# Moving query copies and norm halves off VectorE, leaving more in PSUM, and loading the bias from reversed rows

### Which function is being tuned?

```python
xn = ln(x, g_norm)                                    # x: 8 x 512 x 512
q = (xn @ Wq).reshape(b, n, 16, 64).transpose(0, 2, 1, 3)
k, v = split(xn @ Wkv)                                # 64 each, shared by the heads
k, v = concat(null_k, k), concat(null_v, v)
q = l2norm(q) * q_scale;  k = l2norm(k) * k_scale
h = silu(ln(pos @ w0 + b0, g0)); h = silu(ln(h @ w1 + b1, g1)); h = h @ w2 + b2
bias[head, i, j] = h[i - j + n - 1, head]
sim = einsum('bhid,bjd->bhij', q, k) * 8 + concat(null_bias, bias)
sim = where(causal | ~mask, -big, sim)
out = einsum('bhij,bjd->bhid', softmax(sim), v)
x = x + ln(out.reshape(b, n, 1024) @ Wout, g_out)
```

### What was edited?

- The copy of the turned high query half into the second operand (qb) moves from VectorE to GpSimd.
- The high half of the inverse norms moves from VectorE to ScalarE, the low half to GpSimd; the factor RSCALE is put into the denominators by one more GpSimd product, and taken out again where the null weights are read.
- The clamp of the query norms moves from VectorE to GpSimd.
- ScalarE no longer copies the projected queries to SBUF; VectorE scales them from PSUM. The scaled outputs stay in the PSUM bank of pv, and the centred rows of the final layernorm stay in their bank; pv of a later pair waits for the low half (o_drained) where it waited for the scaled output (on_made).
- Keys, values and mask are written with the last token first, and the bias rows are made in the other direction with the masked part in front, so that a bias tile is read from the 16 rows with a step of one element per partition. The table in DRAM and its copies are gone.
- The order tables have new numbers.

```diff
-PV_RUNS = [[(0, 1, 2, 0), (3, 3, 2, 2)], [(2, 2, 2, 1), (7, 1, 1, 3)], [(5, 3, 2, 2)], [(9, 1, 1, 3)]]
+PV_RUNS = [[(0, 2, 2, 0), (5, 4, 2, 2)], [(1, 3, 2, 1), (8, 1, 1, 3)], [(3, 4, 2, 2)], [(6, 1, 1, 3)]]
...
-STORES_IN_RUN = {1: ((), (0, 1)), 2: ((), (3,)), 3: ((2,), ())}
+STORES_IN_RUN = {1: ((), (0, 1)), 2: ((), (3,)), 3: ((), (2,))}
...
-DN_AT = [12]
+DN_AT = [9]
...
-RR_AT = [20]
-PNAT_AT = [18]
-HI_AT = [7, 17]
-LO_AT = [5, 15]
+RR_AT = [19]
+PNAT_AT = [24]
+HI_AT = [7, 16]
+LO_AT = [5, 18]
+RH_AT = [22]
+RL_AT = [21]
 KT_AT = 14
-QB_AT = 10
+QB_AT = 6
...
-    table = nc.dram_tensor("bias_table", (H, P * RW), F32).ap()
     rows = nc.dram_tensor("bias_rows", (H, RW), F32).ap()
...
-            def copy_rows(pairs, done):
-
-                for p in pairs:
-                    sp.dma_start(table[2 * p:2 * p + 2, :].rearrange("a (p u) -> p a u", p=P),
-                                 bass.AP(rows.tensor, 2 * p * RW, [[0, P], [RW, 2], [1, RW]])).then_inc(done, 16)
 
             def load_bias(b, p):
 
+                wait(sp, rows_out, 16 if is_first(b) and p == 0 else 0)
...
-                src = bass.AP(table.tensor, 2 * p * P * RW + P - 1, [[RW - 1, P], [P * RW, 2], [1, N]])
+                src = bass.AP(rows.tensor, 2 * p * RW, [[1, P], [RW, 2], [1, N]])
                 sp.dma_start(tb[p % 2][:], src).then_inc(tb_in[p % 2], 16)
...
-                pe.matmul(o, qa[p % 2][:, h, rows], ka[:, 0:S_N[t]], start=True, stop=False)
-                pe.matmul(o, qb[p % 2][:, h, rows], kb[0:DH + 1, 0:S_N[t]], start=False, stop=True).then_inc(qk_ps, 1)
+                pe.matmul(o, qa[p % 2][:, h, rows], ka[:, N - S_N[t]:], start=True, stop=False)
+                pe.matmul(o, qb[p % 2][:, h, rows], kb[0:DH + 1, N - S_N[t]:], start=False, stop=True).then_inc(qk_ps, 1)
...
-                    wait(pe, on_made, at(b, PAIRS, p - OBANKS + 1))
+                    wait(pe, o_drained, at(b, PAIRS, p - OBANKS + 1))
...
-                    wait(act, qn_ready, n - 1)
-                    act.activation(qf[:, i % 2], rows, ACT.Copy).then_inc(done, 1)
...
-                            act.activation(ot_hi[:, i, :], rb[:], ACT.Copy).then_inc(oh_made, 1)
+                            act.activation(ot_hi[:, i, :], ps_ob[i % OBANKS][:], ACT.Copy).then_inc(oh_made, 1)
...
+            def high_norms(b, p):
+                act.wait_ge(rr_ready, at(b, PAIRS, p + 1))
+                turned(act, b, p, 0)
+                act.activation(rr_parts[:, 0], rr[:, 2 * p:2 * p + 2, :], ACT.Copy).then_inc(rhi_made, 1)
...
+                        pool.tensor_scalar(qssg[:, i % 2, :], qss[:, i % 2, :], 1e-24, None, ALU.max).then_inc(qssg_made, 1)
...
-                pool.tensor_tensor(den[:, s:s + 2, :], rs[:, s:s + 2, :], pn[:, s:s + 2, :], ALU.add).then_inc(den_ready, 1)
+                pool.tensor_tensor(den[:, s:s + 2, :], rs[:, s:s + 2, :], pn[:, s:s + 2, :], ALU.add).then_inc(sum_ready, 1)
+                pool.wait_ge(sum_ready, at(b, PAIRS, p + 1))
+                pool.tensor_tensor(den[:, s:s + 2, :], den[:, s:s + 2, :], shrink[:].rearrange("p (h t) -> p h t", h=2), ALU.mult
+                                   ).then_inc(den_ready, 1)
+
+            def low_norms(b, p):
+                pool.wait_ge(rhi_made, at(b, PAIRS, p + 1))
+                pool.tensor_tensor(rr_parts[:, 1], rr[:, 2 * p:2 * p + 2, :], rr_parts[:, 0], ALU.subtract).then_inc(parts_made, 1)
+
+            def copy_high_queries(b, p):
+                qa_turned(pool, b, p)
...
+                wait(pool, biased, at(b, 64, 8 * (p - 1)))
...
+                pool.tensor_copy(qb[p % 2][0:DH], qa[p % 2][0:DH]).then_inc(qb_ready, 1)
...
-                drained(dve, b, f"q{c}", i)
+                wait(dve, qn_ready, n - 1)
                 dve.wait_ge(rq_ready, n + 1)
-                dve.tensor_tensor(qf[:, i % 2], qf[:, i % 2],
-                                  rq[:, i % 2, :].unsqueeze(2).broadcast_to([P, HC, DH]), ALU.mult).then_inc(qf_ready, 1)
+                dve.tensor_tensor(qf[:, i % 2], bank[:, :].rearrange("p (h d) -> p h d", h=HC),
+                                  rq[:, i % 2, :].unsqueeze(2).broadcast_to([P, HC, DH]), ALU.mult).then_inc(done, 1)
...
-                dve.scalar_tensor_tensor(res[t % 2][:], og[:], crs[:, t % 2, :], res[t % 2][:], ALU.mult, ALU.add).then_inc(res_made, 1)
+                dve.scalar_tensor_tensor(res[t % 2][:], bank[:], crs[:, t % 2, :], res[t % 2][:], ALU.mult, ALU.add).then_inc(done, 1)
...
-                off = (T - 1 - t) * P
                 dve.tensor_tensor_reduce(pr[:, h, S_AT[t]:S_AT[t] + S_N[t]], ps_s[i % SBANKS][:, 0:S_N[t]],
-                                         tb[p % 2][:, h, off:off + S_N[t]], 1.0, nsn[:, t, 2 * p + h:2 * p + h + 1],
+                                         tb[p % 2][:, h, 0:S_N[t]], 1.0, nsn[:, t, 2 * p + h:2 * p + h + 1],
                                          ALU.add, ALU.min, mn[:, s, t:t + 1]).then_inc(biased, 1)
...
-                dve.tensor_tensor(rb[:], ps_ob[p % OBANKS][:], rb[:], ALU.mult).then_inc(on_made, 1)
+                dve.tensor_tensor(ps_ob[p % OBANKS][:], ps_ob[p % OBANKS][:], rb[:], ALU.mult).then_inc(on_made, 1)
...
-                turned(dve, b, p, 0)
-                wait_apart(rr_ready, at(b, PAIRS, p + 1))
-                dve.tensor_scalar(rr_parts[:, 0], rr[:, 2 * p:2 * p + 2, :], RSCALE, None, ALU.mult).then_inc(rhi_made, 1)
...
-                    if step == QB_AT and pair(b, p + 2)[0] is not None:
-
-                        qb_, qp = pair(b, p + 2)
-                        qa_turned(dve, qb_, qp)
-                        dve.tensor_copy(qb[qp % 2][0:DH], qa[qp % 2][0:DH]).then_inc(qb_ready, 1)
```

More of the change, by code:

```diff
@@ L65 @@
 FILL = {
[8 rows of a table removed]
[8 rows of a table added]
 }
-ROWS_IN_RUN = {0: (0, 1), 2: (2, 3), 1: ()}
+ROWS_IN_RUN = {0: (1,), 2: (2, 3), 1: (0,)}
 X_IN_RUN = {0: (0, 1), 1: (2, 3), 2: ()}
-STORES_IN_RUN = {1: ((), (0, 1)), 2: ((), (3,)), 3: ((2,), ())}
+STORES_IN_RUN = {1: ((), (0, 1)), 2: ((), (3,)), 3: ((), (2,))}
 EVICTS = {
-    0: [(6, -1, 6), (7, -1, 11)],
+    0: [(6, -1, 8), (7, -1, 13)],
     1: [],
     2: [],
[L84 to L88, removed]
+    3: [(0, 0, 0), (1, 0, 4)],
+    4: [(2, 0, 1)],
+    5: [(3, 0, 7)],
+    6: [(4, 0, 4)],
+    7: [(5, 0, 8)],
 }
@@ L93 @@
     'kv+': [-3],
-    'kvn': [2, 6],
+    'kvn': [-1, 4],
     'nn': [3],
@@ L97 @@
     'xt': [-7, -3, 5],
-    'c+': [3, 5],
-    'q0+': [2, 7, 10],
+    'c+': [2, 6],
+    'q0+': [3, 7, 9],
     'q1+': [2, 6, 8],
-    ('c+', 1): [-1, 5],
-    ('xt', 1): [-7, -5, 3],
-    ('q0+', 0): [2, 7, 11],
+    ('c+', 1): [0, 4],
+    ('xt', 1): [-8, -3, 5],
+    ('q0+', 0): [2, 7, 13],
     ('q0+', 1): [3, 7, 8],
-    ('c+', 3): [2, 4],
+    ('c+', 3): [2, 3],
+    ('q1+', 0): [1, 6, 8],
+    ('xt', 0): [-7, -2, 4],
+    ('q0+', 2): [4, 9, 14],
+    ('q1+', 1): [1, 3, 9],
+    ('q1+', 3): [2, 3, 8],
+    ('c+', 2): [2, 5],
 }
 ACT_STAGES = {
[L108 to L123, removed]
+    'kv+': [3],
+    'nul+': [0],
+    'kvn': [0],
+    'pnt': [-4],
+    'xt': [2],
+    'q0+': [-1, 7],
+    'q1+': [-1, 7],
+    'rn': [-1],
+    ('xt', 2): [2],
+    ('q0+', 2): [-2, 10],
+    ('xt', 3): [0],
+    ('q1+', 2): [0, 5],
+    ('xt', 0): [2],
+    ('rn', 0): [0],
+    ('rn', 5): [-3],
+    ('q1+', 1): [1, 6],
     ('q0+', 0): [0, 8],
+    ('rn', 6): [-1],
+    ('q1+', 3): [-1, 7],
 }
 POOL_STAGES = {
-    'kvn': [2],
+    'kvn': [-4],
     'xt': [-11],
[L129 to L135, removed]
+    'c+': [-2],
+    'q0+': [-1, 6],
+    'q1+': [-1, 4],
+    ('q0+', 0): [0, 11],
+    ('q1+', 0): [3, 20],
+    ('q1+', 1): [2, 14],
+    ('q0+', 2): [2, 11],
     ('c+', 1): [0],
     ('xt', 1): [-9],
-    ('q0+', 1): [-2, 8],
-    ('c+', 2): [0],
+    ('q0+', 1): [0, 7],
+    ('c+', 2): [-2],
 }
-DN_AT = [12]
+DN_AT = [9]
 PN_AT = [14]
 DEN_AT = [14]
-RR_AT = [20]
-PNAT_AT = [18]
-HI_AT = [7, 17]
-LO_AT = [5, 15]
+RR_AT = [19]
[4 more added lines that the diff above has]
+RL_AT = [21]
 KT_AT = 14
-QB_AT = 10
+QB_AT = 6
 OL_LAG = 1
@@ L295, in build @@
         half = sb("half", [P, H])
+        shrink = sb("shrink", [P, 2 * T])
         eps = sb("eps", [P, T])
@@ L356, in build @@
         rb = sb("rb", [P, N])
-        og = sb("og", [P, D])
-        ksq, kh = og[:, 0:T * DH].rearrange("p (t d) -> p t d", t=T), og[:, T * DH:].rearrange("p (t d) -> p t d", t=T)
+        ksq, kh = sb("ksq", [P, T, DH])[:], sb("kh", [P, T, DH])[:]
         nk_row, ks_row = rb[:, 0:DH], rb[:, DH:2 * DH]
@@ L404, in build @@
         h_turned = sem("h_turned"); h_drained = sem("h_drained"); h_mm = sem("h_mm"); tab_ps = sem("tab_ps"); tab_made = sem("tab_made")
-        tab_out = [sem("tab_out0"), sem("tab_out1"), sem("tab_out_mid"), sem("tab_out_rest")]; rows_out = sem("rows_out")
+        rows_out = sem("rows_out")
         passed = sem("passed"); sp_passed = sem("sp_passed")
@@ L595, in store @@
                 sp.wait_ge(weights, 1)
-                sp.wait_ge(res_made, at(b, T, t + 1))
```

(55 more changed lines are left out.)

12 lines of the change are left out of this document (3 added, 9 removed), and 16 rows, old and new, of the table FILL.

### What did one profiled run look like?

One profiled execution on the slowest core, in us unless ns is written; L12 is line 12 of the kernel. 1 busy time (PEld: TensorE's weight loads), 2 busy tenths in 40 slices (PEclk: granted clock), 3 DMA queues, 4 the chain that ended last, 5 costly groups with the idle time before them and its releaser, 6 DMA issues. The chain is left out here.

```text
span 1269.8 us, 21995 instructions
## 1 busy us (share of the span) xinstructions
PE 952.2 (75%) x5984; PEld 626.1 (49%) x5984; DVE 955.5 (75%) x2161; ACT 717.2 (56%) x1665; POOL 602.3 (47%) x679
## 2 busy tenths in 40 slices
PE   0647568688777888678777788778787788779668
PEld 0333245456554555456454555455554455556346
DVE  7454878896787777886888777977788776987753
ACT  4243656674666446664567546664567546674660
POOL 4123545564455435554465434554465444664440
PEclk9878768889888788888888798888887898889669
DMA  4104976566656566456555566466565656566761
GB/s 170 47 12 130 226 177 135 112 169 151 142 127 156 126 161 137 110 146 163 132 129 136 133 151 148 115 155 149 131 134 134 147 139 151 133 152 168 174 139 59
DMA packets 447290, 174.82 MB, mean 138 GB/s; under 512 B 413144, under 2 KB 413664, under 8 KB 447216
## 3 DMA queue, kind: packets, MB, share of 16 engines
q1 hardware_dynamic: 447216, 174.06, 57.0%
HBM read 62.80 MB, written 13.67 MB: 60 GB/s over the span
## 5 line engine op out<-in xcount | busy, mean ns | idle before, releaser
L1123 POOL TENSOR_TENSOR hl<-pr,hl 128x1280 f16<-128x1280 f32 x128 | 341.5, 2668 | 205.1 <-ACT hl L1035 204.8
L1005 ACT ACTIVATE pr<-pr,mn 128x512 f32<-128x512 f32 (+3 forms) x512 | 284.7, 558 | 266.9 <-DVE mn L1400 264.6
L1400 DVE CUSTOM_DVE_ANT_0 pr<-ps_s,tb,nsn 128x512 f32<-128x512 f32 (+3 forms) x512 | 267.5, 546 | 128.5 <-PE ps_s L779 100.5
L778 PE MATMUL ps_s<-ka,qa 128*128 128x512 f16 (+3 forms) x512 | 178.4, 353 | 218.2 <-DVE mn L1400 178.1
L778 PEld LDWEIGHTS ps_s<-ka,qa 128*128 128x128 f16 x512 | 52.6, 103 | 326.8 <-DVE mn L1400 201.9
L795 PE MATMUL ps_o<-pt,v 128*64 128x256 f16 (+1 forms) x2304 | 173.2, 305 | 4.8 <-issue 4.8
L779 PE MATMUL ps_s<-kb,qb 65*128 65x512 f16 (+3 forms) x512 | 175.5, 353 | 0.0
L1035 ACT ACTIVATE hl<-pr 128x1280 f16<-128x1280 f32 x128 | 161.4, 1261 | 1.4 <-DMA pt<-hl 0.7
L1055 POOL TENSOR_TENSOR rq<-qssg,half 128x8 f32<-128x8 f32 x64 | 105.7, 1652 | 109.1 <-DVE qssg L1331 109.1
L795 PEld LDWEIGHTS ps_o<-pt,v 128*64 128x64 f16 x2304 | 125.1, 131 | 56.2 <-issue 45.0
L716 PE MATMUL ps_g<-wq_hi,xt_hi 128*128 128x512 f32 x256 | 114.0, 446 | 0.0
(11 more groups left out here) (156 smaller groups left out, 1649.4 us busy)
## 6 DMA issues: line engine op xcount, KB each, us to landing
tb<-bias_table SPq DMA_DIRECT2D x64, 512.0 KB, 4.2
xs<-x SPq DMA_DIRECT2D x32, 256.0 KB, 3.4
res<-x SPq DMA_DIRECT2D x32, 256.0 KB, 3.6
out<-res SPq DMA_DIRECT2D x32, 256.0 KB, 2.3
bias_table<-bias_rows SPq DMA_DIRECT2D x8, 640.0 KB, 8.3
pt<-hl SPq DMA_TRANSPOSE x129, 4.2
pt<-L_cond_Wq SPq DMA_DIRECT2D x4, 512.0 KB, 5.6
pt<-L_cond_Wout SPq DMA_DIRECT2D x4, 512.0 KB, 3.4
```

What stands on the lines that cost most here:

```text
L778: pe.matmul(o, qa[p % 2][:, h, rows], ka[:, 0:S_N[t]], start=True, stop=False)
L1005: act.activation(e, e, ACT.Exp, bias=mn[:, s, t:t + 1], scale=-1.0, accum_out=rs[:, s, t:t + 1]).then_inc(exp_done, 1)
L1123: pool.tensor_tensor(hl[h][:, S_ALL:2 * S_ALL], pr[:, h, :], hl[h][:, 0:S_ALL], ALU.subtract).then_inc(pl_made, 1)
L1400: dve.tensor_tensor_reduce(pr[:, h, S_AT[t]:S_AT[t] + S_N[t]], ps_s[i % SBANKS][:, 0:S_N[t]], tb[p % 2][:, h, off:off + S_N[t]], 1.0, nsn[ ...
```

### What were the times without the change?

| what | value |
|---|---|
| median of 3 runs | 1268.84 us (1257.57 to 1269.52) |
| profiled execution | 1271.63 us, span 1269.8 us |
| mean granted TensorE clock | 0.843 |
| TensorE matmul busy | 952.2 us (75%) |
| VectorE busy | 955.5 us (75%) |
| ScalarE busy | 717.2 us (56%) |
| GpSimd busy | 602.3 us (47%) |
| DMA bytes | 174.82 MB, mean 138 GB/s |

### What was expected?

The prediction took the hand-over between TensorE and VectorE as the limit, neither engine's throughput alone. Its sum was 1268.8 - 104 (steady batches) - 8 (start) = 1157 us, range 1090 to 1220.

### Faster or slower?

Run time went down by 4.2%.

| | before | changed |
|---|---|---|
| median | 1263.2 us (four runs) | 1209.49 us (1206.95 to 1214.31) |
| ratio | | 0.9579, 95% interval 0.9508 to 0.9651 |
| span of the profiled execution | 1269.8 us | 1206.7 us |
| mean granted TensorE clock | 0.843 | 0.850 |
| VectorE busy | 955.5 us | 740.5 us |

A forecast was written before the change was run, and what follows sets the result against it.

The forecast's parts named there:

- The limit: Steady part: the TensorE-VectorE hand-over bounds; score matmuls idle 218.2 us, 178.1 until VectorE has taken an earlier score tile from PSUM.
- 13 reach the end: Steady batches: of 20.8 us a batch leaving VectorE, 13 shorten the kernel, the rest lost to TensorE's order; 104 us.
- What VectorE sheds: VectorE's stream: query copy (98.9 us) and high norm halves (67.2 us) leave it, 166.1 us; scaling and clamp counted as nothing.
- mostly wait for something: High norm halves on VectorE: 1050 ns for eight elements a partition is mostly waiting, which ScalarE and GpSimd now bear.
- The opening: Start of the kernel: one 8.3 us table copy leaves the path to the first bias load, gaining 8 us.
- loads from the same few KB: Bias loads: same bytes, now all from a few KB; even a slower load fits into a pair of 17.5 us.
- The way to the other side: GpSimd's copy delays its low halves, which feed the transposes: 134 us against 99 saved, about 1304 us; slower given 0.07.
- bounded at 2.1 us a pair: GpSimd's added query copy: at most 2.1 us a pair, 17 us on 71 us busy in a 140 us batch.

### Why the direction was right and half of the gain was missing

The forecast was 1157 us, between 1090 and 1220; the kernel took 1209.5 us, so the direction and the range held, and of the 112 us forecast 53.7 came.

The main cause of the 53.7 us is that the query copy, the norm halves and the clamp left VectorE. Put back there in the changed kernel, with all else kept but the copy's step, they take it to 1291.8 us, 82 us up. The change as a whole needs the new order too: with the old order tables it took 1351.8 us. The move by itself does not: made in the old order, with the copy ahead of GpSimd's low half, and with queries and centred rows left in SBUF as before, the move (together with the bias rows and the scaled outputs in PSUM) gives 1224.0 us, 41 us less than the kernel before. The new order, with queries and centred rows in PSUM, adds the rest, about 15 us by these medians; the intervals of the two ratios, 0.9508 to 0.9651 and 0.9625 to 0.9864, just overlap, so its size is loose.

- *The limit: TensorE waits until VectorE has taken scores out of PSUM.* Right. That wait fell from 178.1 to 75.0 us, and a batch from 141.8 to 133.5 us.
- *Of 20.8 us a batch taken from VectorE, 13 reach the end, 104 us in all.* This is the term that was mis-sized: the wait that VectorE's scores end fell by 103.1 us, but a batch by 8.3 us and not by 13. TensorE's idle time fell by only 51 us, since other waits appeared or grew: 20.8 us for the copy on GpSimd (none before), 14.6 us in the batches for query tiles that stay in their bank (none before), 11.7 against 6.2 us for centred rows, 9.1 us for the low halves of x (none before) and 29.9 against 23.8 us for x tiles from VectorE. The sum had counted nothing for these. Holding the banks is dearest in the old order, 69 us (1293.0 against 1224.0 us); with the new tables 14.6 and 11.7 us of waits are left of it. That 103.1 is so near to 104 is luck: no row stood behind the 13, and VectorE's busy time fell by 215.0 us, not by 166.1, the low norm halves (36.2 us) and the clamp (24.3 us) having left it too.
- *What VectorE sheds is what its rows show, 98.9 us for the copy.* Wrong as an account. A copy takes 0.41 us when GpSimd is not in a long instruction, 26 us for all 64; the other 73 us were standing. With the copy alone moved and well placed (1256.6 us), VectorE's busy time fell by 25.5 us and the kernel by 0.4%, because four other instructions that read SBUF took over the standing (149.3 to 231.2 us). The prediction saw that the norm halves "mostly wait for something" and gave that wait to ScalarE and GpSimd; there they take 199 and 196 ns. The wait did not move with them: part of it goes to other VectorE instructions that read SBUF (in the changed kernel two of these grew by 40 us), and it shrinks as such instructions leave VectorE or read PSUM. The Trainium skill, page "SBUF — State Buffer", section "Who interferes with whom", says that a VectorE instruction with two SBUF inputs contends with a GpSimd instruction that reads SBUF, that one in a two-port mode contends with GpSimd too, and that one with at most one SBUF input outside those modes does not. The trace agrees: the last product of a row tile took 2.82 us during a long GpSimd instruction and 0.75 us otherwise with its inputs in SBUF, and 0.75 and 0.74 us with one of them in PSUM. The copy, with its one input in SBUF, took 1.99 against 0.41 us, as a two-port mode would have it; no row names its mode.
- *The opening gives 8 us.* Not so: the mask row of the first batch came 2.9 us earlier, and with the bias rows alone it came 0.5 us earlier and the kernel before took 1265.6 against 1261.2 us. The last product ahead of the first scores waited 6.62 us for a weight load, so the table copies were not on the path there. That loads from the same few KB are no slower held: 4.4 us against 4.2.
- *The way to the other side: GpSimd's copy delays the low halves, 1304 us.* The danger was there, in another form: the copy itself, behind a low half or the root of the query norms, kept TensorE waiting 146.7 us when it was moved alone, for 1268.7 us; with the old tables and the copy late in GpSimd's order, the whole change took 1351.8 us. Its price was bounded at 2.1 us a pair and is 1030 ns.

Left open: how the gain of the move divides among the norm halves, the clamp and the scaled outputs in PSUM, and which numbers of the new tables matter. Of the 82 us with the work back on VectorE, 37.1 us by the two profiles are TensorE's busy time, at a mean granted clock of 0.827 against 0.850; why it grew was not tested. Leaving the centred rows in PSUM is not among the causes in the new order (1210.3 us without it). Queries or scaled outputs in SBUF in the new order were not tried.

### What carries over to other kernels?

An instruction's busy time can be largely a stall on another engine, and moving that instruction alone can hand most of the stall to others, as here (98.9 us moved, 25.5 us shed): compare its shortest and its mean duration before counting what it sheds. Keeping a result in PSUM spares a copy but holds the bank through a longer chain, so look at what waits for that bank; in the old order it cost 69 us here. In kernels where every engine works in a fixed order, look at what stands just ahead of work moved to another engine, and look for the old wait under a new name. Put ahead of GpSimd's low half, the copy moved alone kept TensorE waiting 5.0 us and not 146.7, though the kernel gained only 12 us by it; in the new order it stands behind a low half and costs 20.8 us of waiting.

### What did the runs show of the hardware?

One VectorE instruction on eight elements a partition took 0.18 us on average when it began outside GpSimd's 128 x 1280 subtraction and 2.41 us when it began while that ran (39 and 25 cases in the kernel before). The same 64 x 1024 fp16 copy takes GpSimd 1030 ns and VectorE 410 ns undisturbed, 1545 ns on average in the kernel before. VectorE's score eviction, which has one input in PSUM, took 546 ns on average in both kernels, with GpSimd busy 47% and 57% of the span.
